# The first seven attention units: one cast and one square on GpSimd, a copy between two exponentials, a projection in two pieces

## What was changed

In units 8 to 14 (`u < C2`), GpSimd makes `xT_hi` and the square of query and key, which ScalarE made; VectorE makes `xT_lo` earlier in its list; ScalarE copies the attention sums between the two exponentials of key block 1 and no longer ahead of both; TensorE projects query and key in two chunks, at key blocks 3 and 4, does the output projection at block 2 (was 5) and the first weight transposes at block 5 (was 4). Later units keep the order that they had.

```diff
@@ TensorE
+                if chunks and chunks[0] > 0:
+                    project_parts(BA[:, 0:2 * D], (xT_hi, xT_lo), (wqkv_hi, wqkv_lo), slice(0, 2 * D), chunks, DC)\
+                        .then_inc(S["pe_qk"], 1)
                     return
...
+                            if j == 2:
+                                attention_projection(t1)
+                            if j == 3:
+                                qk_projection(ta, t3, 0)
                             if j == 4:
-                                qk_projection(ta, t3)
+                                qk_projection(ta, t3, 1)
+                            if j == 5:
                                 weight_transposes(weights[0])
-                            if j == 5:
-                                attention_projection(t1)
@@ ScalarE
                     exps(a, 0)
-                    attention_sums(ap)
-                    exps(a, 1)
+                    if u < C2:
+                        exps(a, 1, (0,))
+                        attention_sums(ap)
+                        exps(a, 1, (1,))
+                    else:
+                        attention_sums(ap)
+                        exps(a, 1)
...
-                x_high(ta)
+                if u >= C2:
+                    x_high(ta)
...
-                square(ta)
+                if u >= C2:
+                    square(ta)
@@ VectorE
                 add_v_bias(tb)
+                if u < C2:
+                    split_x(ta)
...
-                split_x(ta)
+                if u >= C2:
+                    split_x(ta)
@@ GpSimd
+            def x_high(t):
+                if t is None:
+                    return
+                pool.wait_ge(d_xT, 16 * (t + 1))
+                wait(pool, "pe_v", "v", t - 1)
+                pool.tensor_copy(xT_hi[:], xT_s[:]).then_inc(S["xs"], 1)
+
+            def square(t):
+                if t is None:
+                    return
+                wait(pool, "vec_qk", "qk", t)
+                wait(pool, "rot", "rot", t - 1)
+                heads = qk[:].rearrange("p (h d) -> p h d", d=HD)
+                pool.tensor_tensor(sq, heads, heads, ALU.mult).then_inc(S["sq_done"], 1)
...
                 repeat_columns(item(u, C3))
+                if u < C2:
+                    x_high(ta)
                 if u > ATTN and tb is not None:
                     rotate_cosine(pool, tb)
                     inverse_norms(tb)
                     rotate(pool, tb)
                     low_parts(pool, tb)
+                if u < C2:
+                    square(ta)
```

More of the change, by code:

```diff
@@ L181, in attention_and_fp4_ffn @@
             "pe_wg": ["t"], "pe_wd": ["a", "b"],
-            "act_xs": ["hi"], "act_sq": ["square"], "act_qk": ["hi"],
+            "xs": ["hi"], "sq_done": ["square"], "act_qk": ["hi"],
             "act_exp": [f"e{j}{p}" for j in range(KB) for p in range(2)],
@@ L525, in x_transposes, with qk_projection @@
                 transposes(BB, x_v, range(DC), tail_unit(t, CQ)).then_inc(S["pe_xT"], 1)
-            def qk_projection(t, t3):
+            def qk_projection(t, t3, *chunks):
                 if t is None:
+                    return
+                if chunks and chunks[0] > 0:
+                    project_parts(BA[:, 0:2 * D], (xT_hi, xT_lo), (wqkv_hi, wqkv_lo), slice(0, 2 * D), chunks, DC)\
+                        .then_inc(S["pe_qk"], 1)
                     return
@@ L533, in qk_projection @@
                     wait_hidden_low(pe, "b", t3)
-                project_parts(BA[:, 0:2 * D], (xT_hi, xT_lo), (wqkv_hi, wqkv_lo), slice(0, 2 * D), range(DC), DC)\
-                    .then_inc(S["pe_qk"], 1)
+                last = project_parts(BA[:, 0:2 * D], (xT_hi, xT_lo), (wqkv_hi, wqkv_lo), slice(0, 2 * D),
+                                     chunks or range(DC), DC)
+                if not chunks:
+                    last.then_inc(S["pe_qk"], 1)
             def v_projection(t):
@@ L674, in _, with exps @@
             act.activation(wqkv_hi[:], wqkv_in, ACT.Copy).then_inc(su_act, 1)
-            def exps(a, j):
+            def exps(a, j, parts=(0, 1)):
                 if a is None:
@@ L680, in exps @@
                 wait(act, "pe_pv", f"o{(j - 3) % KB}", a if j >= 3 else a - 1)
-                for p in range(2):
+                for p in parts:
                     wait(act, "pe_sc", f"s{j}{p}", a)
@@ L690, in x_high @@
                 wait(act, "pe_v", "v", t - 1)
-                act.activation(xT_hi[:], xT_s[:], ACT.Copy).then_inc(S["act_xs"], 1)
+                act.activation(xT_hi[:], xT_s[:], ACT.Copy).then_inc(S["xs"], 1)
             def square(t):
@@ L698, in square @@
                 act.activation(sq, qk[:].rearrange("p (h d) -> p h d", d=HD), ACT.Square)\
-                   .then_inc(S["act_sq"], 1)
+                   .then_inc(S["sq_done"], 1)
             def qk_high(t):
@@ L871, in split_x @@
                     return
-                wait(dve, "act_xs", "hi", t)
+                wait(dve, "xs", "hi", t)
                 wait(dve, "pe_v", "v", t - 1)
@@ L881, in add_qk_bias @@
                 wait(dve, "rot_s", "rot_s", t - 1)
-                wait(dve, "act_sq", "square", t - 1)
+                wait(dve, "sq_done", "square", t - 1)
                 dve.tensor_tensor(qk[:], BA[:, 0:2 * D], qkvb[:, 0:2 * D], ALU.add).then_inc(S["vec_qk"], 1)
@@ L909, in squared_norms @@
                     return
-                wait(dve, "act_sq", "square", t)
+                wait(dve, "sq_done", "square", t)
                 wait(dve, "pool_rn", "clamp", t - 1)
```

## What the kernel has to compute

```python
qkv = x @ qkv_w.T + qkv_b                       # 8192 x 768
q, k = rotate(q, sin, cos), rotate(k, sin, cos) # by pairs of columns
q, k = q / norm(q), k / norm(k)                 # per head
out = softmax(q @ k.T * 0.25) @ v               # per head
x = layernorm(x + out @ out_w.T + out_b)
# feed-forward, 704 hidden; inputs and weights rounded to FP4 in blocks of 16, with a scale each
h = silu(fp4(x) @ fp4(w_gate).T) * (fp4(x) @ fp4(w_up).T)
x = layernorm(x + fp4(h) @ fp4(w_down).T)
```

## Baseline

| what | before |
|---|---|
| median of three runs | 1599.85 us |
| the profiled execution: time / span | 1601.05 / 1599.3 us |
| mean granted TensorE clock, share of full | 0.985 |
| busy over the span: PE, ACT, DVE, POOL | 94%, 83%, 77%, 57% |
| 120 to 140 us, busy of 20 us: PE, ACT, DVE, POOL | 16.98, 18.25, 12.03, 11.20 us |
| 180 to 200 us, the same | 16.90, 16.68, 13.58, 10.13 us |
| 280 to 300 us, the same | 20.00, 18.17, 16.22, 12.93 us |
| GpSimd, 74 to 222 us: cast 128x256 (L1217) / product 128x512 (L269), mean of one | 0.395 / 1.274 us |
| division by the sums (L933), start in units 12 and 13 | 172.11, 194.92 us |

### One profiled run, no edit

How to read it: one execution, slowest core, us unless ns; L and a number is a source line. 1 busy time by engine, 2 the same in 40 slices (tenths; PEclk the granted TensorE clock), 3 DMA queues, 4 the chain that set the end, 5 groups by cost and what they waited for, 6 DMA issues and landing times.

```text
span 1599.3 us, 30753 instructions
## 1 busy us (share of the span) xinstructions
PE 1501.0 (94%) x10548; PEld 812.6 (51%) x10548; DVE 1229.8 (77%) x2757; ACT 1331.7 (83%) x1773; POOL 904.3 (57%) x807
## 2 busy tenths in 40 slices
PE   4778889999999999999999999999999999999886
PEld 3322235555555555555555555555555555545676
DVE  6756667787887878787887888888888787666885
ACT  2479789998998899999998999888998999999432
POOL 6745556665666666665676666665666664111322
PEclk9999999999999999999999999999999999999988
DMA  3412322223223222223223222323223221111100
GB/s 105 90 43 61 77 64 53 69 71 68 63 59 71 68 74 58 64 71 68 65 58 71 68 74 55 68 71 68 61 61 71 68 63 55 38 40 41 49 29 14
DMA packets 235243, 99.27 MB, mean 62 GB/s; under 512 B 158544, under 2 KB 226256, under 8 KB 235088
## 3 DMA queue, kind: packets, MB, share of 16 engines
q1 hardware_dynamic: 234656, 96.45, 24.0%
q10 hardware_dynamic: 432, 0.85, 0.2%
HBM read 38.01 MB, written 25.69 MB: 40 GB/s over the span
## 4 chain that ended last, share of the span: by engine, by line
PE 71%; ACT 11%; DVE 8%; issue 7%; SPq 1%; DMA 1%; POOL 0%; ACTq 0%; POOLq 0%; DVEq 0%
PE bank L429 30%; PE pv L421 21%; PE scores L406 14%; ACT prob L683 8%; PE bank L439 3%; PE scores L429 1%; DVE rot_c L919 1%; DVE x_v L850 1%; PE bank L436 1%; DMA osum<-inverse_sums 1%; ACT xT_hi L691 1%; DVE xT_lo L874 1%; ACT qk L709 1%; DVE h L855 1%; ACT rot_s L698 0%
## 5 line engine op out<-in xcount | busy, mean ns | idle before, releaser
L683 ACT ACTIVATE prob<-scores 128x1024 f32<-128x1024 f32 x1024 | 994.6, 1026 | 99.1 <-PE scores L406 94.8
L421 PE MATMUL pv<-prob,vbuf 128*32 128x512 f32 x4096 | 503.4, 604 | 0.0
L406 PE MATMUL scores<-qT,kT 64*128 64x512 f16 x2048 | 333.2, 386 | 28.8 <-ACT prob L683 26.5
L1209 POOL TENSOR_TENSOR rnorm<-ssqc,mhalf 128x32 f32<-128x32 f32 x64 | 355.4, 5554 | 5.4
L1236 POOL TENSOR_TENSOR ve<-mv,epsb 128x1 f32<-128x1 f32 x128 | 59.9, 468 | 408.9 <-DVE mv L958 314.4
L406 PEld LDWEIGHTS scores<-qT,kT 64*128 64x128 f16 x2048 | 80.9, 93 | 354.9 <-ACT prob L683 246.7
L421 PEld LDWEIGHTS pv<-prob,vbuf 128*32 128x32 f32 x4096 | 104.6, 109 | 247.2 <-issue 245.3
L260 POOL TENSOR_TENSOR qk<-rot_c,qk 128x512 f16<-128x512 f32 x112 | 131.2, 1192 | 156.8 <-ACT qk L709 156.8
L429 PE MATMUL bank<-wgu_hi,xqT_hi 128*128 128x352 f32 x456 | 168.4, 369 | 0.0
L429 PE MATMUL bank<-wgu_hi,xqT_lo 128*128 128x352 f32 x456 | 147.2, 323 | 0.0
L429 PE MATMUL bank<-wgu_lo,xqT_hi 128*128 128x352 f32 x456 | 147.0, 322 | 0.0
(11 more groups left out here) (122 smaller groups left out, 2910.1 us busy)
## 6 DMA issues: line engine op xcount, KB each, us to landing
attn_outT<-osb SPq DMA_DIRECT2D x64, 256.0 KB, 2.0
xT_s<-in_xT SPq DMA_DIRECT2D x64, 128.0 KB, 2.2
oraw<-attn_outT SPq DMA_DIRECT2D x128, 64.0 KB
osum<-inverse_sums SPq DMA_DIRECT2D x128, 64.0 KB
xb<-in_x SPq DMA_DIRECT2D x64, 128.0 KB, 2.6
out<-y SPq DMA_DIRECT2D x64, 128.0 KB, 2.4
h<-in_gate_up_w SPq DMA_DIRECT2D x11, 128.0 KB, 2.1
kT<-qk SPq DMA_TRANSPOSE x64, 3.2
```

Source lines behind the costliest of these rows:

```text
L406: last = pe.matmul(scores[:, p, ab, :], kT[rows, k_pair + p, j * P:(j + 1) * P], qT[rows, q_pair + p, :], start=True, stop=True, tile_posi ...
L421: last = pe.matmul(pv[r:r + 2 * HD, :], values, prob[:, (a * KB + j) % 3, hh, :], start=j == 0, stop=j == KB - 1, tile_position=(0, r))
L683: act.activation(prob[:, (a * KB + j) % 3, 2 * p:2 * p + 2, :], scores[:, p, :, :], ACT.Exp, scale=SM_SCALE).then_inc(S["act_exp"], 1)
L1209: pool.tensor_tensor(rnorm[:, t % 2, :], ssqc[:], mhalf[:].broadcast_to([P, 2 * H]), ALU.pow)\
```

## Timing with the edit

New time over old: 0.9978, so close to no change.

The changed kernel takes 1596.50 us against 1601.16 us before (medians of 20 runs each); the ratio is 0.9978, with a 95% interval from 0.9969 to 0.9986, so it is faster by about 3.5 us (2.2 to 5.0), or by 4.7 us by the medians. A second session gave the same ratio, 0.9978 (0.9966 to 0.9991). Single runs of either kernel spread over 5 to 9 us, so one trace shows where time goes in one execution, and the runs show how much it is.

What follows compares the result with a forecast made beforehand. ScalarE was taken to bound units 9 to 11, a loop units 12 to 14, TensorE from unit 15. Gains of 6.5 us less 2.8 given back make -3.7, with removed waits -4.5: 1595.3 us, range 1589.5 to 1600.

Steps and rivals of the forecast that it cites:

- ScalarE's pace: Units 9 to 11: ScalarE sets the pace; moved work and shorter waits save up to 2.5 us a unit, counted as 1.7.
- GpSimd has room for it: Units 9 to 11: GpSimd, 11.2 of 20 us busy, can take 0.40 + 1.27 us more.
- About 1.5 us more from unit 8 and from the large weight tile in unit 9: Units 8 and 9: about 1.5 us more gained, as the large tile's transposes no longer hold up block 5.
- The loop of units 12 to 14: Division, inverse norms, normalising, weight transposes and SyncE queue close a 22.8 us loop; about 2.8 us of 6.5 given back.
- the 1 us for unit 12: Units 12 and 13: inverse-sum store queues behind a weight load awaiting transposes, now one block later; 1 us counted.
- The cast ahead of the rotation on GpSimd: Units 13 and 14: the cast goes ahead of the rotation on GpSimd, costing 0.4 us each.
- Nothing changes from unit 15 on: From unit 15 TensorE is full, so what is won or lost by then stays.
- 0.8 us for removed waits: A little more gain from the removed waits, taking the sum from -3.7 to -4.5 us.
- The forecast's strongest danger: Queue put off 2.5 us in three units, GpSimd holding up normalising, ScalarE's gain becoming waiting: about 1603 us; slower 0.08.

## Afterwards

### Why the prediction was right in its sum, and where its terms were off

The forecast was 1595.3 us, 4.5 us less than before, with 48% for faster by over 0.3% and 44% for a time within 0.3%. Measured were 1596.50 against 1601.16 us, ratio 0.9978 (0.9969 to 0.9986): 3.5 us less by the ratio and 4.7 by the medians, in the second of these brackets either way. The main cause is that ScalarE, busy for 91% of units 10 and 11 before, lost the cast and the square to GpSimd: with these two moved alone the kernel took 0.9950 (0.9935 to 0.9965) of the time before, with TensorE's new order and the copy alone 0.9982 (0.9970 to 0.9993). The second cause is TensorE's new order in unit 9, which fell from 25.98 to 21.36 us with the order and the copy alone; 2.2 us of this go with the later weight transposes. In the one trace of each, the two halves win alike in units 8 to 14 (3.7 and 3.8 us), so how the gain is shared between them is not settled. Part of what is won in units 8 to 11 is given back in units 12 to 14. All unit times in this part run from VectorE's normalising of query and key in one unit to that in the next.

- ScalarE's pace, counted as 1.7 us a unit: right, and if anything low. Units 10 and 11 fell from 19.71 us each to 17.88 and 18.11 in one trace and to 17.01 and 17.26 in another, 1.6 to 2.7 us less. With cast and square moved alone the two units fell by 3.07 us together, with the order and the copy alone by 1.82; the whole change gave 3.43 and 5.15.
- GpSimd has room for it: right. The cast took 0.40 us there (0.45 on ScalarE) and the square 1.06 on average (0.62 on ScalarE; 1.27 had been counted). The Trainium skill, GPSIMD Engine Reference, section 4.1 (Engine selection), says that GpSimd is about half as fast as VectorE in elementwise work on two inputs and near line rate on one. The trace agrees: the rotation's product of 128x512 took 1.36 us on GpSimd after the change, the product of the same size in VectorE's normalising 0.69.
- About 1.5 us more from unit 8 and from the large weight tile in unit 9, whose transposes come one key block later: too small for unit 9. Unit 9 fell by 5.1 us in the first trace and 5.0 in the second, from 25.98 to 20.86 and 20.95; 1.7 of this had been counted as ScalarE's pace. Where the transposes of this tile stood at block 4, ScalarE waited up to 5.1 us for scores in that unit, at block 5 at most 1.0. Of two kernels that differ in the transposes' block, unit 9 took 23.07 us with block 4 and 20.86 with block 5. The clock does not make this difference: TensorE's granted clock over unit 9 was 0.93 and 0.92 in these two, and at 1.00 unit 9 took 20.95 us. Before the change it was 0.87, and part of the 5 us may belong to that execution. Unit 8 cost 1.94 us in the first trace and won 0.73 in the second; its granted clock was 0.86 in the first, 1.00 in the second and 0.95 before.
- The loop of units 12 to 14, from one division by the sums through the weight transposes and the SyncE queue to the next, gives back about 2.8 us: right in mechanism, too small. The traces gave back 3.5 and 4.8 us. The term that was mis-sized is the 1 us for unit 12, which lost 2.1 and 3.1: the reciprocal of the sums came 6.9 us earlier in the first trace, but its store stayed in the SyncE queue behind the weight load and the block-5 transposes, 3.4 us behind the reciprocal where it had been 1.0. With the transposes back at block 4 in all units the store came 2.0 us behind it, VectorE's wait for the DMA ahead of the division fell from 6.31 to 4.43 us (4.39 before the change), and units 12 and 13 together fell from 49.7 to 47.2 us. The time stayed at 1597.0 us; in unit 9 the transposes at block 4 cost 2.2 us again. The tie is to the transposes and not to the reciprocal: over eight traces of the kernels compared here they started 3.6 to 5.7 us behind the normalising of unit 12, and that unit took from 23.2 to 26.3 us in nearly the same order.
- The cast ahead of the rotation on GpSimd, counted at 0.4 us in each of units 13 and 14: of the right size in one pair of traces, not settled. With cast and square back on ScalarE in units 12 to 14 these took 73.10 us, 0.85 less than the first trace of the change and 2.15 less than the second. Most of the give-back stayed.
- Nothing changes from unit 15 on: right as far as was looked at, units 15 to 17 took 67.11 us before and 67.13 after.

The gain of units 8 to 11 was 6.6 us in the first trace, as counted (6.5), because unit 8 lost what unit 9 won beyond its count, and 10.9 in the second; the give-back was undercounted in both. The net gain of 3.1 and 6.1 us lies on both sides of the forecast, which had added 0.8 us for removed waits that its 1.7 us a unit already held: that it came so near is in part luck. The forecast's strongest danger, 1603 us by a queue put off a whole key block (2.5 us) in three units, came true in part: the queue was late in units 12 and 13, and what it cost stayed under the gain of units 8 to 11. What stays open: moving cast and square alone has the best ratio of all, 0.9950, with an interval (0.9935 to 0.9965) wholly below that of the whole change, while its one trace, of its slowest execution, shows units 8 to 14 0.6 us shorter than the first trace of the whole change and 2.4 us longer than the second; five runs and that trace don't say whether the rest of the change truly costs time on the whole.

### What to carry to other kernels

Where one engine is busy for over 90% of a stage, look for work to move off it: here some 1.0 us a unit taken off ScalarE was worth 1.5 us a unit in units 10 and 11, and nothing in units 12 and 13 (47.8 us against 46.3 before). Follow the gain into the next stage, and look for what stands there in program order behind something that was moved later. A queue that issues loads and stores in program order can pass the delay of one load on to what stands behind it; here a step moved by one block for TensorE's sake won 2.2 us at one large tile and lost 2.5 us two units on. With runs that spread by several microseconds, compare unit times in several traces, and the ratio over many runs.

### What the runs showed of the hardware

In the kernel before, VectorE's subtraction of two SBUF operands for the low part of x (128x256) took 1.08 us beside GpSimd's sum of rotated parts, and ended at 119.86 us, just behind it (118.30 to 119.57 us). After the change it comes earlier in VectorE's list, in unit 10 beside GpSimd's power of 128x32 (5.45 us), and took 0.50 us there, 0.41 to 0.50 over the seven units. The rows before, and then after:

```profile
118.30 1.27 POOL L276 TENSOR_TENSOR rot_c<-rot_c,rot_s 128x512 f32<-128x512 f32 x1
...
118.78 1.08 DVE L874 TENSOR_TENSOR xT_lo<-xT_s,xT_hi 128x256 fp32r<-128x256 f32 x1 [4.14 <-ACT xT_hi L691]
```

```profile
128.33 5.45 POOL L1228 TENSOR_TENSOR rnorm<-ssqc,mhalf 128x32 f32<-128x32 f32 x1
...
128.35 0.50 DVE L890 TENSOR_TENSOR xT_lo<-xT_s,xT_hi 128x256 fp32r<-128x256 f32 x1
```

The Trainium skill, SBUF — State Buffer, section "SBUF: two separate sides", says that an operation of VectorE with two SBUF inputs and one of GpSimd that reads SBUF shut each other out for the whole instruction. The first reading agrees; the second does not (GpSimd's spans in the profile are rough, but this one is long), as the subtraction started at 128.35 us, inside the power (128.33 to 133.78 us), and ended long before it; by these rows a long power by itself does not hold VectorE up.

TensorE's clock fell at the end of the new wait. Windows of 1 us in unit 12 of the kernel after (columns: window, its length, busy time of PE, PEld, DVE, ACT and POOL with instructions, granted clock, DMA share, GB/s):

```profile
167.00:168.00 1.00, 0.00 (x0) 0.00 (x0) 0.00 (x0) 0.00 (x0) 0.00 (x0) 1.00 0.60 159
168.00:169.00 1.00, 0.00 (x0) 0.00 (x0) 0.91 (x3) 0.00 (x0) 0.67 (x1) 1.00 0.00 0
169.00:170.00 1.00, 0.57 (x2) 0.29 (x2) 1.00 (x3) 0.00 (x0) 1.00 (x4) 0.71 0.00 0
170.00:171.00 1.00, 1.00 (x7) 0.31 (x10) 1.00 (x1) 0.27 (x1) 1.00 (x2) 0.50 0.00 0
```

TensorE was idle for 4.75 us at full clock (2.4 GHz), and its first transposes behind the wait took 0.66 us, at half of it (1.2 GHz). Before the change, behind a wait of 2.61 us, the clock was still full and they took 0.41 us; it fell to half there too, but a little later, and over the whole of unit 12 the granted clock was 0.85 before and 0.93 and 0.87 in the two traces after. Nor does the fall need the longer wait: with the transposes back at block 4 in all units the wait was 2.65 us, and they took 0.62 us, with a granted clock of 0.75 over the window from 168 to 169 us and 0.50 in the next. So the clock does not explain what unit 12 gave back. Why unit 8 had it at 0.86 in one execution and 1.00 in another the runs don't show.
